# A two-layer graph network: the node features loaded once, early, instead of block by block between the layers

## What was changed

x is loaded by five DMAs of ten blocks each into z_all (each block's place holds x until the normed block is written over it). In the short path, which this input takes, the loads are issued after the weights for later and before the loads for tile 8. The two loads of x per block between the layers, their buffers and their semaphores are gone, and the loads of the edge lists are issued at the pipeline's first step instead of its fifth.

```diff
+XP = 5
...
+        room = bb_s[:, :, :, :, :].rearrange("p r c a f -> p (r c a f)").bitcast(F32)
+        z_all, room = room[:, 0:NP], room[:, NP:RB * Q * 2 * H]
...
+                def node_rows():
+
+                    for k in range(0, NB, NB // XP):
+                        sp.dma_start(z_all[:, P * k:P * (k + NB // XP)].rearrange("p (k f) -> p k f", f=D),
+                                     d["x"][P * k:P * (k + NB // XP), :].rearrange("(k p) f -> p k f", p=P)).then_inc(s_nodes, 16)
...
                     all_of_b()
                     later_weights()
+                    node_rows()
                     with sp.Fori(1, IT - 1) as i:
                         body(i)
...
                 sp.wait_ge(s_w, 16 * 14)
+                sp.wait_ge(s_nodes, 16 * XP)
...
-                    if k == 4:
+                    if k == 0:
                         edge_loads()
                     if k == 30:
                         edge_stores()
-                    if live[1]:
-                        b = k - 1
-                        r = rows(d["x"], b)
-                        at_least(sp, s_at_ps, b - 1)
-                        sp.dma_start(xa[:, v, :], r).then_inc(s_xa[v], 16)
-                    if live[3]:
-                        b = k - 3
-                        r = rows(d["x"], b)
-                        at_least(sp, s_y1, b - 1)
-                        sp.dma_start(xr[:, v, :], r).then_inc(s_xr[v], 16)
...
-                        pe.wait_ge(s_xa[u], loads(b, u))
                         at_least(pe, s_at, b)
-                        pe.transpose(bank[2][:, 0:P], xa[:, u, :], ident)
+                        pe.transpose(bank[2][:, 0:P], cols(z_all, b), ident)
...
-                        dve.wait_ge(s_xr[v], loads(b, v))
                         at_least(dve, s_y, b - 1)
-                        dve.scalar_tensor_tensor(y1[:, v, :], xr[:, v, :], 2.0, bn2[:, :], ALU.mult, ALU.add).then_inc(s_y1, 1)
+                        dve.scalar_tensor_tensor(y1[:, v, :], cols(z_all, b), 2.0, bn2[:, :], ALU.mult, ALU.add).then_inc(s_y1, 1)
```

More of the change, by code:

```diff
@@ L155, in program @@
         bb_s = sb("bb_s", [P, RB, Q, 2, H], F32R)
+        room = bb_s[:, :, :, :, :].rearrange("p r c a f -> p (r c a f)").bitcast(F32)
+        z_all, room = room[:, 0:NP], room[:, NP:RB * Q * 2 * H]
         s_turn, s_aggr = sem("pool_turn"), sem("dve_aggr")
-        s_w = sem("weights")
+        s_w, s_nodes = sem("weights"), sem("node_rows")
         s_bst = [sem(f"n0_bst{r}") for r in range(RB)]
@@ L686, in long @@
                         sp.wait_ge(s_st[q], TILES // 2 * 16)
+                    sp.wait_ge(s_pre, 2 * TILES)
+                    sp.wait_ge(s_u, 2 * TILES)
+                    node_rows()
                 for r in range(RA):
@@ L1041, in _ @@
                 dve.tensor_tensor(rcp[:, :], inverse[:, :], flag[:, :], ALU.mult)
-        room = bb_s[:, :, :, :, :].rearrange("p r c a f -> p (r c a f)").bitcast(F32)
-        z_all, room = room[:, 0:NP], room[:, NP:RB * Q * 2 * H]
         zt_all = sb("zt_all", [P, NP])
@@ L1053, in program @@
             mean = tmp("mean", [P, 2, D])
-            xa, xr = tmp("xa", [P, 2, D]), tmp("xr", [P, 2, D])
             at = room[:, 3 * RN * P + 2 * H:3 * RN * P + 4 * H].rearrange("p (q f) -> p q f", q=2)
@@ L1074, in program @@
                 sem("e_" + x) for x in "edges conv ended turned ranked tables stored".split())
-            s_xa = [sem(f"n1_xa{q}") for q in range(2)]
-            s_xr = [sem(f"n1_xr{q}") for q in range(2)]
             s_pst = [sem(f"n1_pst{q}") for q in range(2)]
```

## The computation

```python
msg_in = concatenate([x[src], x[dst]], axis=-1)
h = relu(msg_in @ Wm1 + bm1); h = relu(h @ Wm2 + bm2)
agg = segment_sum(h @ Wm3 + bm3, dst) / clip(count, 1)
upd = relu(concatenate([x, agg]) @ Wn1 + bn1) @ Wn2 + bn2
z = layernorm(x + (x + upd))                 # layer 0 ends: x is needed twice here

msgs = z[dst] @ Wd + z[src] @ Ws + edge_weight[:, None] * ww + bm
agg = where(deg > 0, segment_max(msgs, dst), 0)
out = layernorm(z + relu(z @ W1a + agg @ W1b + b1) @ W2 + b2)
```

## The kernel as it stood

| | |
|---|---|
| time, median of 3 | 2229.57 us (2229.51 to 2229.74) |
| profiled execution: its own time | 2228.34 us |
| profiled execution: span | 2226.6 us |
| TensorE busy | 93% of the span |
| VectorE, GpSimd, ScalarE busy | 69%, 68%, 47% |
| first layer's tiles | from about 67 to 1066 us |
| between the layers | from about 1069 to 1211 us |
| loads of x between the layers | 50 of xa and 50 of xr, 64 KB each, 1.8 and 2.0 us to landing |

### Profiler output for the unedited kernel

The page is one execution under the profiler, slowest core; times in us unless marked ns, Lnnn a source line. Parts: engine busy times, 40 slices in busy tenths (PEclk is TensorE's granted clock), DMA queues, the critical chain, the costliest instruction groups (busy, mean ns, idle before and its releaser), DMA issues. The chain is left out here.

```text
span 2226.6 us, 51324 instructions
## 1 busy us (share of the span) xinstructions
PE 2072.6 (93%) x13516; PEld 1916.2 (86%) x13516; DVE 1528.9 (69%) x3255; ACT 1051.9 (47%) x2630; POOL 1517.5 (68%) x1614
## 2 busy tenths in 40 slices
PE   8799999999999999999798799899899898999798
PEld 7699999999999999999797688788788787787687
DVE  7699999999999999999576344444445444544454
ACT  3588888888888888888465111111111111111111
POOL 4777777777777777776000777777777777777774
PEclk9899999999999999999899555655655656555655
DMA  9855555555555555554332233333333333333332
GB/s 340 286 156 153 156 156 156 156 156 156 155 155 155 156 156 156 156 155 128 80 102 77 78 83 83 84 82 84 83 83 83 82 83 84 84 83 82 83 83 48
DMA packets 191583, 276.04 MB, mean 124 GB/s; under 512 B 43027, under 2 KB 147014, under 8 KB 189990
## 3 DMA queue, kind: packets, MB, share of 16 engines
q0 software_dynamic: 63680, 156.86, 26.0%
q1 hardware_dynamic: 126006, 115.41, 17.7%
q10 hardware_dynamic: 1840, 3.09, 0.4%
HBM read 247.43 MB, written 27.75 MB: 124 GB/s over the span
## 5 line engine op out<-in xcount | busy, mean ns | idle before, releaser
L1439 POOL DMA_INDIRECT ga<-p_t,ia x784 | 744.2, 949 | 409.6 <-issue 211.3
L570 POOL DMA_INDIRECT ga<-a_t,ia x768 | 733.1, 955 | 237.9 <-issue 234.0
L1634 ACT COPY ga<-psum 128x512 f32<-128x512 f32 x196 | 114.7, 585 | 858.4 <-PE psum L1546 858.4
L780 PE MATMUL psum<-wm_hi,h_hi 128*128 128x256 f32 x1568 | 451.5, 288 | 0.6 <-DVE m_lo L996 0.5
L781 PE MATMUL psum<-wm_lo,h_hi 128*128 128x256 f32 x1568 | 434.5, 277 | 0.0
L782 PE MATMUL psum<-wm_hi,h_lo 128*128 128x256 f32 x1568 | 434.0, 277 | 0.0
L1683 DVE TENSOR_TENSOR_SCAN ga<-rel,ga,psum 128x512 f32<-128x512 bf16 x196 | 250.7, 1279 | 195.2 <-PE psum L1537 193.4
L1555 PEld LDWEIGHTS psum<-bias,ga 128*128 128x128 f32 x1568 | 345.2, 322 | 0.7 <-DVE bias L1691 0.7
L1555 PE MATMUL psum<-bias,ga 128*128 128x64 f32 x1568 | 342.1, 397 | 0.3 <-issue 0.3
L1537 PE MATMUL psum<-diag,ga 128*128 128x128 f32 x784 | 207.5, 416 | 101.9 <-DMA ga<-p_t,ia 101.7
L864 ACT ACTIVATE m_hi<-psum 128x512 fp32r<-128x512 f32 x392 | 234.1, 597 | 132.2 <-DVE psum L990 121.4
(11 more groups left out here) (177 smaller groups left out, 3347.3 us busy)
## 6 DMA issues: line engine op xcount, KB each, us to landing
rel<-pen_t SPq DMA_DIRECT2D x196, 128.0 KB, 3.0
rel<-rel_t SPq DMA_DIRECT2D x192, 128.0 KB
win<-bb_t SPq DMA_DIRECT2D x384, 64.0 KB
ga<-a_t,ia POOLq DMA_INDIRECT x784
ga<-p_t,ia POOLq DMA_INDIRECT x784
bb_t<-bb_s SPq DMA_DIRECT2D x12, 1024.0 KB, 10.4
a_t<-a_s SPq DMA_DIRECT2D x12, 512.0 KB, 6.3
xa<-in_x SPq DMA_DIRECT2D x50, 64.0 KB, 1.8
```

The lines of the kernel that those rows point to most:

```text
L570: pool.indirect_dma_start(ga[:, s, j, :], None, a_t, bass.IndirectOffsetOnAxis(ap=ia[:, s, j:j + 1], axis=0)).then_inc(s_g[s], 16)
L780: pe.matmul(out, h1_hi[:, q, k, here], wm2_hi[:, k, :], start=(jj == 0 and k == 0), stop=False)
L1439: pool.indirect_dma_start(gp[:, s, j, :], None, p_t, bass.IndirectOffsetOnAxis(ap=ia[:, s, j:j + 1], axis=0)).then_inc(s_g[s], 16)
```

## Timing with the edit

New time over old: 1.0018, so close to no change.

| | before | changed |
|---|---|---|
| time, median of 16 | 2228.67 us | 2232.09 us |
| ratio, 95% interval | | 1.0018 (1.0011 to 1.0025) |
| profiled execution, span | 2226.6 us | 2230.9 us |
| TensorE busy | 93% | 93% |
| moved by all DMA | 276.04 MB | 272.74 MB |

The kernel became slower by 0.18%. The forecast was 2230.5 us in a range of 2222.5 to 2237.5, "no change within 0.2%"; the interval lies mostly inside that band.

The account below looks back on a forecast made before the run. TensorE was taken to bound both places where the change acts. The sum was 2229.6 - 9 + 11 = 2231.6 us; with the gain more certain than the cost, it named 2230.5 us, range 2222.5 to 2237.5.

Parts of the forecast that it names:

- The gain: Between the layers: TensorE's 7.28 us idle for x's load of block 4 and 1.5 us at a lower clock vanish, about 9 us.
- The loss: First layer: x's five loads ahead of tile 8's loads make VectorE, then TensorE, wait; cost about 11 us.
- When the selection of tile 8 is due: First layer: VectorE built this selection at 104.12 before the change, only 6 us after rel's issue at 98.08.
- When x is over: First layer, SyncE's queue: x takes an estimated 16 us from 97 on, ends near 113, rel a microsecond later.
- The clock behind the wait: First layer: after waiting for tile 8's selection, TensorE's clock may fall once more, for 1.5 us.
- slower: Strongest way: gathers and x share the engines badly, x ends near 119, wait 16 us, time 2237 us; chance 0.29.
- same: Whole kernel: gain and cost nearly cancel, no change within 0.2%, at 2230.5 us; chance 0.42.

## Afterwards

### Why the prediction was right, and where its steps were off

The main cause of the measured outcome: a burst of 3.28 MB in five loads was put into SyncE's queue ahead of the loads of the tiles, and VectorE waited 11.02 us for rel of tile 8, the edges' places from which it builds that tile's selection matrix. The first layer became 13.8 us longer, which outweighs the 9.0 us gained between the layers. With the same bytes spread over the layer, 64 KB for every four tiles, the kernel took 2218.8 us instead of 2232.1; with only the five loads added to the kernel before, it took 2241.8. The mechanism and both terms were forecast; two sizes inside the larger term were wrong by 6 and 7.5 us and nearly cancelled by luck.

- **The gain, forecast as 9 us, measured as 9.0 us.** The forecast took the 7.28 us that TensorE idled for one load of x between the layers and 1.5 us for the lower clock behind it, and held that the other loads of x were hidden. The stretch between the layers fell from 149.9 to 140.9 us. With only the edge lists moved it stayed at 150.3 us, and with only the five loads of x added at 149.5, so the cause that the forecast gave, that nothing waits for those loads any more, is the one that acts.
- **The loss, forecast as about 11 us, measured as 13.8 us.** The path is as forecast: rel behind x in one queue, VectorE held at the selection of tile 8, TensorE behind it within a microsecond (121.46 and 122.18), its clock down to 0.50. Full DMA engines alone did not do it: with the loads of tiles 8 to 11 issued from ScalarE's queue beside the same burst, at a DMA share of 1.12, the first layer was only 2.5 us longer than before.
- **When the selection of tile 8 is due: wrong.** The forecast put it at 104.12 us. In the changed kernel the selection at 104.55 went through without any load issued behind x, so it is that of tile 7, and tile 8's is the one that stood at 109.91 in the kernel before. The slack was therefore nearly 6 us larger than forecast.
- **When x is over: 7.5 us too early.** The forecast said 16 us from 97 on, ending near 113, and rel a microsecond later. The last of x landed at 120.5, and rel was used at 121.46, so the microsecond holds. The 16 us for the moving itself were nearly right too: from 101 to 118 SyncE's queue moved 3.34 MB in 6629 packets, with 305 GB/s over all queues, of which the gathers took about a third (1.83 MB). What was left out lies at both ends. From 97 to 101 the queue moved only 0.18 MB in 715 packets, for the weights were still ahead of x, and from 118 to 120.5 the engines were no longer full. The two misses almost cancel, which is luck: nearly 6 us more slack, 7.5 us more delay, a wait of 11.0 us against "some 10".
- **The clock behind the wait: 2.5 us, forecast as 1.5.** The delay grew from 11.6 to 14.0 us over the next tile, in which the granted clock was 0.50. With half of x loaded the wait was 2.9 us, the clock stayed at 1.00, and the delay did not grow. The forecast had the size from a shorter wait. This term and the wait, 1 us each over what was forecast, are most of the missing 3 us.
- **What was not foreseen:** SyncE is held in issuing (5.60 us for one load, 15.7 us for the five). By the semaphore events of the trace, rel landed at 121.0 instead of 102.7, which is 18.2 us later; 15.8 of these stand before its issue and 2.4 between issue and landing. Whether it would have come sooner with SyncE free was not tried. The packets speak against it, since those of rel went out only as x ran out, from 117 on.

The forecast gave "slower" a chance of 0.29, and "same" 0.42. The sum of its terms was 2231.6 us, and it named 2230.5 because the cost was the less certain term; the cost came out larger, not smaller. Part of the nearness to 2232.1 is luck as well: the forecast started from a time before of 2229.6 us, and over 16 executions it is 2228.7. As a difference, its terms gave +2.0 us and the measurement +3.4.

The Trainium skill, DMA: Bandwidth & Descriptors, section Queues, rings and completion order, says that SyncE and ScalarE each have rings of their own on the same 16 DMA engines, that each ring is consumed in order, and that a DMA engine takes turns between the rings. The trace with tile 8's loads on ScalarE's queue agrees: issued from 97.77 on beside the burst, they had moved by 107, while in SyncE's queue rel's packets went out only as x ran out, from 117 on. The same page, section Issuing engines are not separate DMA queues, says that starting DMAs from several engines saves only the time of initiating them. Here the measurement differs, and decides. Part of what the second queue won is time of that kind, the 15.7 us for which SyncE issued x. But rel from ScalarE's queue also landed before a load of x that had been issued a microsecond ahead of it (105.8 against some 110.7 us, by the semaphore events), and the first layer went from 13.8 to 2.5 us over its old length.

### What to carry to other kernels

Here a load moved to a time with spare bandwidth was free only where it fitted into the slack of what stood behind it in the same queue. Look up when the next load behind it is due, and count by tile number which consumer that is. Either cut the bulk load into pieces that go behind the urgent loads of each round, as the 64 KB pieces did here at no cost, or give the urgent loads another queue. When two traces differ little in all, cut both at the same events before explaining anything: here +13.8 and -9.0 us stood behind +4.3.

### What the runs showed of the hardware

- Issuing isn't always cheap: a load of 640 KB in pieces of 512 B, behind others of its kind in SyncE's queue, took 5.60 us to issue where a small one takes 0.43, and a load of rel took 1.74 instead of 0.35. This load of rel, issued at 113.88 right behind x, sent its packets only as x ran out, from 117 on; the last of x landed at 120.5.
- Left idle for 10.9 us in the first layer of the changed kernel, TensorE fell to a granted clock of 0.50 and kept it for some 5 us after it had work again (from 122.18 to about 127.5); between the layers of the kernel before the same followed a wait of 7.3 us (0.50 from 1086 to 1091, 0.92 from 1091 to 1096). These two waits cost 2.5 and 1.5 us on top of their own length. After a wait of 2.8 us, with half of x loaded, the clock was still 1.00.
- With ScalarE's queue in use beside SyncE's full one (DMA share 1.12 in 5 us windows), a load of 128 KB took 8.1 us from issue to landing, against 4.7 us in the kernel before, and landed ahead of a load of 640 KB issued before it in the other queue.
